# Layer 1's three input projections in passes of seven block products, with their weights split beforehand; one batch's decays broadcast by DMA

**Trace summary.** How to read it: one execution, slowest core, us unless ns; L and a number is a source line. 1 busy time by engine, 2 the same in 40 slices (tenths; PEclk the granted TensorE clock), 3 DMA queues, 4 the chain that set the end, 5 groups by cost and what they waited for, 6 DMA issues and landing times.

```text
span 1722.7 us, 19644 instructions
## 1 busy us (share of the span) xinstructions
PE 1654.5 (96%) x7500; PEld 1359.8 (79%) x7500; DVE 1018.9 (59%) x1383; ACT 653.7 (38%) x968; POOL 217.8 (13%) x175
## 2 busy tenths in 40 slices
PE   4599999999999999999999999999999999999995
PEld 2487878888878888888888888888888888888884
DVE  4988767777987777763438654436677212431234
ACT  4385653366533334332222322223322112433233
POOL 2300000020000000002212023200000221226220
PEclk9799999999999999999999999999999999999998
DMA  6234435531386677786567765458688111116212
GB/s 262 98 117 146 171 110 166 185 121 63 133 305 244 229 262 263 246 304 208 180 208 257 252 193 189 147 153 281 203 300 277 37 49 49 49 62 214 65 40 98
DMA packets 113884, 298.80 MB, mean 173 GB/s; under 512 B 11648, under 2 KB 28160, under 8 KB 113792
## 3 DMA queue, kind: packets, MB, share of 16 engines
q1 hardware_dynamic: 113264, 297.55, 50.7%
q10 hardware_dynamic: 528, 0.00, 0.0%
HBM read 217.82 MB, written 79.69 MB: 173 GB/s over the span
## 4 chain that ended last, share of the span: by engine, by line
PE 90%; DVE 5%; issue 2%; ACT 2%; POOL 1%; DMA 0%; DVEq 0%; SPq 0%; POOLq 0%; ACTq 0%
PE A L1422 22%; PE A L1424 21%; PE A L1423 21%; PE C L1424 7%; PE C L1422 7%; PE C L1423 7%; DVE st L987 1%; DVE hs L1049 1%; PE C L1447 1%; PE C L1440 1%; PE C L1494 0%; DVE xz L1000 0%; DVE wr_l L1124 0%; PE C L1478 0%; PE C L1559 0%
## 5 line engine op out<-in xcount | busy, mean ns | idle before, releaser
L1422 PE MATMUL A<-act_h,wr_h 128*128 128x512 f32 x788 | 310.4, 394 | 6.1 <-DVE stage L1223 2.9
L1424 PE MATMUL A<-act_h,wr_l 128*128 128x512 f32 x788 | 307.7, 390 | 0.0
L1423 PE MATMUL A<-act_l,wr_h 128*128 128x512 f32 x788 | 307.3, 390 | 0.0
L726 ACT ACTIVATE w_h<-wq 128x512 fp32r<-128x512 f32 x112 | 71.0, 634 | 412.5 <-PE C L1424 329.3
L713 ACT ACTIVATE wr_h<-raw 128x512 fp32r<-128x512 f32 x216 | 135.6, 630 | 220.6 <-PE A L1424 138.9
L1131 DVE TENSOR_TENSOR w_l<-wq,w_h 128x512 fp32r<-128x512 f32 x112 | 77.7, 694 | 220.0 <-ACT w_h L726 220.0
L1124 DVE TENSOR_TENSOR wr_l<-raw,wr_h 128x512 fp32r<-128x512 f32 x216 | 148.5, 688 | 74.0 <-ACT wr_h L713 72.5
L1422 PEld LDWEIGHTS A<-act_h,wr_h 128*128 128x128 f32 x788 | 148.4, 188 | 39.5 <-DVE stage L1223 3.3
L1422 PE MATMUL A<-w_h,hr_h 128*128 128x512 f32 x448 | 174.5, 389 | 0.7 <-DVE acc L1330 0.7
L1424 PE MATMUL A<-w_h,hr_l 128*128 128x512 f32 x448 | 174.3, 389 | 0.0
L1423 PE MATMUL A<-w_l,hr_h 128*128 128x512 f32 x448 | 174.3, 389 | 0.0
(11 more groups left out here) (197 smaller groups left out, 2504.6 us busy)
## 6 DMA issues: line engine op xcount, KB each, us to landing
h_raw<-left SPq DMA_DIRECT2D x112, 512.0 KB, 4.6
wq<-w SPq DMA_DIRECT2D x224, 256.0 KB, 3.1
raw<-slabs SPq DMA_DIRECT2D x96, 512.0 KB, 3.7
left<-stage SPq DMA_DIRECT2D x58, 512.0 KB, 3.8
a<-left SPq DMA_DIRECT2D x32, 512.0 KB, 7.2
left<-a SPq DMA_DIRECT2D x32, 512.0 KB, 6.8
left<-sa SPq DMA_DIRECT2D x16, 512.0 KB, 2.6
acc<-x_mid SPq DMA_DIRECT2D x16, 512.0 KB, 4.8
```

The costliest lines, as they stand in the source:

```text
L726: nc.scalar.activation(w2_h[:, u % RING, :], wq[u % 2][W_FROM[p]][:], ACT.Copy).then_inc(sem["w2h_ready"], 1)
L1422: nc.tensor.matmul(dst, hi, rhs_hi, start=first, stop=False, skip_group_check=onto)
L1423: nc.tensor.matmul(dst, hi, rhs_lo, start=False, stop=False, skip_group_check=onto)
L1424: return nc.tensor.matmul(dst, lo, rhs_hi, start=False, stop=last, skip_group_check=onto)
```

**Starting point.**

- median of three runs: 1724.56 us (1723.84 to 1724.58)
- the profiled execution's own time: 1724.55 us
- its span: 1722.7 us
- TensorE matmuls: 1654.5 us busy (96%), 7500 instructions
- VectorE: 1018.9 us busy (59%)
- ScalarE: 653.7 us busy (38%)
- GpSimd: 217.8 us busy (13%)
- chain that ended last: TensorE 90%, VectorE 5%, issue 2%, ScalarE 2%, GpSimd 1%
- DRAM read, written: 217.82 MB, 79.69 MB: 173 GB/s over the span
- granted TensorE clock, mean: 0.989

**Computes.**

```python
# layer 0, x: (2, 1024, 32, 32) f32
xn = ln(x, g_ssm, b_ssm)                              # over the last two axes
dt = softplus(einsum('bsrc,c->bsr', xn, w_dt) + b_dt)
log_a = dt * -exp(log_A);  cs = cumsum(log_a, axis=1)
M[b,t,j,r] = exp(cs[b,t,r] - cs[b,j,r]) for t >= j, else 0
ssm = einsum('btjr,bjrc->btrc', M, xn) + x            # the kernel runs it as a scan over t
fn  = ln(ssm, g_ffn, b_ffn).reshape(b, s, 1024)
x1  = ssm + gelu(fn @ W1 + bb1) @ W2 + bb2            # W1 1024 x 4096, W2 4096 x 1024

# layer 1, on x1 with 1024 channels and 32 x 32 positions
t, p, g = (einsum('oc,bchw->bohw', W, x1) for W in (Wt, Wp, Wg))   # each W 512 x 1024
att[b,k] = sum_n(alpha_k * p**k * g);   y = sum_k(att[b,k] * alpha_k * t**k),  k = 0, 1, 2
z   = einsum('oc,bchw->bohw', Wz, y)                  # Wz 1024 x 512
zn  = (z - mean(z)) * rsqrt(var(z) + eps)             # mean, var over all of a batch's z
out = zn * gn_w[c] + gn_b[c] + x1
```

**Change tried.** Layer 1's channels and output tiles are paired so that Wg, Wp and Wt make six units per pass (two tiles by two halves of the channels each), and seven passes of block products per batch, in the order P1, P2, P6, P5, P3, P7, P4, take the place of the eight blocks. A unit is 12 matmuls into one of six banks. The weights' seven combinations of each of the six pairs (42 items) and Wz's 8 items are formed and split into high and low parts once, on ScalarE and VectorE, beside units 9 to 79 of the FFN's second product, stored in DRAM (512 KB each), and loaded again for each batch through a ring of four; GpSimd no longer splits them. x1's combinations are formed in place on VectorE before each pass, so x1 of batch 1 is also written to DRAM, and read back at the end for the residual. g, p and t are collected in SBUF, the sums for att are taken from there, and y and z of the batches follow: batch 0's y beside batch 1's first passes, batch 1's y beside batch 0's z. Batch 1's decays are written to DRAM and broadcast back, four transfers to a tile, and the scan reads them from SBUF.

```diff
-SLABS = 4 * OT
-TILES_GP = 4 * OT
-TILES_T = TILES_GP + 2 * OT
-TILES = TILES_T + 2 * ST
-GP_ORDER = [(0, 0), (0, 1), (1, 0), (1, 1)]
+OFFSETS1 = [(0, 2), (1, 3), (4, 6), (5, 7), (8, 9), (10, 11)]
+PAIRS1 = len(OFFSETS1)
+G_PAIRS, P_PAIRS, T_PAIRS = (0, 2), (1, 3), (4, 5)
+UNITS1 = PRODUCTS * PAIRS1
+Z_SLAB = 3 * OT
+ITEM_ORDER = (P1, P2, P6, P4, P5, P7, P3)
+ITEMS = UNITS1 + ST
+ITEM_AT = [*range(9, 15), *range(17, 31), *range(33, 47), *range(64, 80)]
+WL_RING = 4
+PASS_POSTS = (P6, P5, P3, P7, P4)
+Y_AT = (3, 5, 7, 9)
+Y_Z = (4, 6, 8, 10)
 POOL_ADDS = (1, 3, 5)
...
+    split1 = nc.dram_tensor("split1", (ITEMS, P, 2, HALF), F32).ap()
+    raw1 = [at(f"raw1_{i}", (32 + 4 * i) * K, [P, ED]) for i in range(2)]
+    item_s = [at(f"item{i}", (188 + 4 * i) * K, [P, 2, HALF], F32R) for i in range(2)]
...
+    wl = [at(f"wl{i}", (32 + 4 * i) * K, [P, 2, HALF], F32R) for i in range(WL_RING)]
+    comb_h = [at(f"comb_h{i}", (136 + 16 * i) * K, [P, KH, HALF], F32R) for i in range(3)]
+    comb_l = [at(f"comb_l{i}", (144 + 16 * i) * K, [P, KH, HALF], F32R) for i in range(3)]
...
+    def item_of(n):
+        if n >= B * UNITS1:
+            return UNITS1 + (n - B * UNITS1) % ST
+        j, i = divmod(n, PAIRS1)
+        return PRODUCTS * i + ITEM_ORDER.index(pass1(j)[1])
...
+    def comb_source(j, k):
+        b, p = pass1(j)
+        return x1_block(b, *{P1: (k, 0), P6: (k, 0), P2: (k + KH, 0), P7: (k, 0), P5: (k, 1), P4: (k + KH, 1),
+                             P3: (k + KH, 0)}[p])
...
+            def store_item(e):
+                sp.wait_ge(sem["item_lo"], e + 1)
+                sp.dma_start(split1[e], item_s[e % 2][:].bitcast(F32)).then_inc(item_out[e % 2], 16)
+                if e < UNITS1:
+                    i, j = divmod(e, PRODUCTS)
+                    for h, last in enumerate((P5, P3)):
+                        if ITEM_ORDER[j] == last:
+                            load_raw1(h, OFFSETS1[i + 1][h] if i + 1 < PAIRS1 else Z_SLAB + h)
+                else:
+                    q, sub = divmod(e - UNITS1, 2)
+                    if sub and q < 2:
+                        load_raw1(q, Z_SLAB + q + 2)
...
+                    if s == DT_AT + 8:
+                        sp.wait_ge(sem["decay1_ready"], 1)
+                        for j in range(4):
+                            sp.dma_start(decays1[:, j * S // 4:(j + 1) * S // 4], dec[j * D:(j + 1) * D, 0, :])\
+                                .then_inc(sem["decay1_out"], 16)
                     for k in range(KT):
+                        if s == (DT_AT + 9 + k if k < 2 else BC_AT + K_STEP * (k - 2) + 2):
+                            if k == 0:
+                                sp.wait_ge(sem["decay1_out"], 64)
+                                sp.wait_ge(sem["c12_ready"], EARLY)
+                            elif k >= 2:
+                                sp.wait_ge(sem["scanned"], KT + k - 1)
+                            for i in range(RPT):
+                                sp.dma_start(decay_b[k % 2][i * D:(i + 1) * D, :],
+                                             decays1[RPT * k + i, :].partition_broadcast(D)).then_inc(decay_in[k % 2], 16)
...
+                if u - 3 in ITEM_AT:
+                    store_item(ITEM_AT.index(u - 3))
...
+            sp.wait_ge(sem["f2_done"], ST * UNITS2)
+            for n in range(2, WL_RING):
+                load_wl(n)
+            sp.wait_ge(sem["spilled2"], 16 * ST)
+            for st in range(ST):
+                sp.wait_ge(sem["f2_added"], f2_sum(PRODUCTS - 1, st))
+                sp.dma_start(x_mid[1][st], acc[1][:, st, :]).then_inc(sem["spilled2"], 16)
+            for n in range(WL_RING, B * (UNITS1 + ST)):
+                if n - WL_RING < B * UNITS1:
+                    sp.wait_ge(sem["l1_done"], n - WL_RING + 1)
+                else:
+                    sp.wait_ge(sem["z_done"], 2 * (n - WL_RING + 1 - B * UNITS1))
...
+            def high_item(e):
+                if e < UNITS1:
+                    i, p = e // PRODUCTS, ITEM_ORDER[e % PRODUCTS]
+                    if p in (P1, P2, P3):
+                        act.wait_ge(raw1_in[int(p == P3)], raw1_loaded(e))
+                    else:
+                        act.wait_ge(sem["item_sum"], 4 * i + {P7: 1, P6: 2, P4: 3, P5: 4}[p])
                 else:
-                    act.wait_ge(sem["w2l_ready"], UNITS2)
-                nc.scalar.activation(w1_hi[:, m % 2, :], raw1[:, m % 2, :], ACT.Copy).then_inc(sem["l1_hi"], 1)
+                    act.wait_ge(raw1_in[(e - UNITS1) // 2 % 2], raw1_loaded(e))
+                if e >= 2:
+                    act.wait_ge(item_out[e % 2], item_stored(e // 2))
+                nc.scalar.activation(item_part(e, 0), item_source(e), ACT.Copy).then_inc(sem["item_hi"], 1)
...
+            def high_comb(j, k):
+                b, p = pass1(j)
+                if j >= 3:
+                    act.wait_ge(sem["l1_done"], PAIRS1 * (j - 2))
+                if p in (P1, P2, P4):
+                    act.wait_ge(sem["f2_added"], f2_sum(PRODUCTS - 1 if b else 4, ST - 1))
+                else:
+                    act.wait_ge(sem[{P6: "fs2_ready", P7: "fs3_ready", P5: "fs1_ready", P3: "fs4_ready"}[p]],
+                                KH * (B + b) + k + 1)
+                nc.scalar.activation(comb_h[j % 3][:, k, :], comb_source(j, k), ACT.Copy).then_inc(sem["fa_hi"], 1)
...
-                nc.vector.tensor_tensor_scan(h, C[:, 0:2, :].rearrange("p a c -> p (a c)") if b else flat(pair(A, k)), h, 0.0,
+                nc.vector.tensor_tensor_scan(h, decay_b[k % 2][:] if b else flat(pair(A, k)), h, 0.0,
...
+            def low_item(e):
+                dve.wait_ge(sem["item_hi"], e + 1)
+                nc.vector.tensor_tensor(item_part(e, 1), item_source(e), item_part(e, 0).bitcast(F32), ALU.subtract)\
+                    .then_inc(sem["item_lo"], 1)
+                if e >= UNITS1:
+                    return
+                i, j = divmod(e, PRODUCTS)
+                qa, qb, qc, qd = (raw_quad(i, w) for w in (QA, QB, QC, QD))
+                dve.wait_ge(sem["item_lo"], e + 1)
+                if ITEM_ORDER[j] == P2:
+                    for h in range(2):
+                        dve.wait_ge(raw1_in[h], raw1_loaded(e))
+                    nc.vector.tensor_tensor(qb, qd, qb, ALU.subtract).then_inc(sem["item_sum"], 1)
+                    dve.wait_ge(sem["item_sum"], 4 * i + 1)
+                    nc.vector.tensor_tensor(qa, qb, qa, ALU.add).then_inc(sem["item_sum"], 1)
+                elif ITEM_ORDER[j] == P6:
+                    dve.wait_ge(sem["item_sum"], 4 * i + 2)
+                    nc.vector.tensor_tensor(qc, qc, qa, ALU.subtract).then_inc(sem["item_sum"], 1)
+                elif ITEM_ORDER[j] == P4:
+                    dve.wait_ge(sem["item_sum"], 4 * i + 3)
+                    nc.vector.tensor_tensor(qa, qd, qa, ALU.subtract).then_inc(sem["item_sum"], 1)
+            def low_comb(j, k):
+                dve.wait_ge(sem["fa_hi"], comb_at(j, k))
+                nc.vector.tensor_tensor(comb_l[j % 3][:, k, :], comb_source(j, k), comb_h[j % 3][:, k, :].bitcast(F32),
+                                        ALU.subtract).then_inc(sem["fa_lo"], 1)
...
+            def x1_sums(b, n, k):
+                done = KH * (B + b) + k + 1
+                a11_, a12_ = x1_block(b, k, 0), x1_block(b, k + KH, 0)
+                a21_, a22_ = x1_block(b, k, 1), x1_block(b, k + KH, 1)
+                if n == 1:
+                    dve.wait_ge(sem["spilled2"], 16 * ST * (b + 1))
+                    nc.vector.tensor_tensor(a21_, a21_, a22_, ALU.add).then_inc(sem["fs1_ready"], 1)
+                    dve.wait_ge(sem["fs1_ready"], done)
+                    dve.wait_ge(sem["fa_lo"], comb_at(PRODUCTS * b + ORDER2.index(P1), k))
+                    nc.vector.tensor_tensor(a11_, a21_, a11_, ALU.subtract).then_inc(sem["fs2_ready"], 1)
+                elif n == 4:
+                    dve.wait_ge(sem["fs2_ready"], done)
+                    dve.wait_ge(sem["fa_lo"], comb_at(PRODUCTS * b + ORDER2.index(P2), k))
+                    nc.vector.tensor_tensor(a12_, a12_, a11_, ALU.subtract).then_inc(sem["fs4_ready"], 1)
+                else:
+                    dve.wait_ge(sem["fs4_ready"], done)
+                    dve.wait_ge(sem["fa_lo"], comb_at(PRODUCTS * b + ORDER2.index(P6), k))
+                    nc.vector.tensor_tensor(a11_, a22_, a11_, ALU.subtract).then_inc(sem["fs3_ready"], 1)
+            def post(b, p, i):
+                bank = bank_1(i)
+                if p == P6:
+                    dve.wait_ge(sem["l1_act"], acted(b, P1, i))
+                    nc.vector.tensor_tensor(u1[i][:], bank, u1[i][:], ALU.add).then_inc(sem["l1_dve"], 1)
+                    return
+                slab, half, n = {P5: (1, 1, None), P3: (1, 0, 1), P7: (1, 1, 2), P4: (0, 1, 3)}[p]
+                dst = block_1(i, slab, half)
+                dve.wait_ge(sem["l1_dve"], posted(b, P5 if p == P7 else P6, i))
```

(168 more changed lines are left out.)

423 lines of the change are left out of this document (169 added, 254 removed).

**Estimate beforehand.** The prediction took TensorE to bound the kernel nearly everywhere. It summed 1724.6 - 39.5 (32.3 projections, 7.2 decays) + 6 (handover) + 4 (third pass) = 1695 us, range 1686 to 1709.

**After the run.** Change in run time: -0.83%.

The changed kernel takes 1710.40 us (median of four runs, 1706.88 to 1713.44) against 1724.57 us before: a ratio of 0.9917, 95% interval 0.9903 to 0.9931, so 14.2 us faster. The forecast was 1695 us with a range of 1686 to 1709; the direction held, the size did not.

What follows compares the result with a forecast made beforehand.

Steps and rivals of the forecast that it cites:

- projections in seven block products: Layer 1's three projections: 1008 matmuls instead of 1152, the 144 fewer at 0.224 us saving 32.3 us.
- The step on the decays: Between units of the first product: 32 matmuls of 512 columns that spread batch 1's decays go, saving 7.2 us.
- The step on the handover: Handover to layer 1: 5.8 MB take 17 us, four units cover 10.8 us, so TensorE waits about 6 us.
- The step on the third pass: FFN's third pass: transfers need about 368 GB/s, above 338, so some 14 units stretch, costing 4 us.
- The passes themselves: New passes: a unit lasts 2.7 us, VectorE keeps up, and weight loads ask for 195 GB/s.
- The slower kernel that the forecast names: VectorE and transfers overrun in third pass and 84 short units, handover wait doubled: about 1742 us; chance of slower 0.03.

**Why the forecast fell short.**

The forecast was a sum: 1724.6 us, less 32.3 for 144 matmuls of the projections, less 7.2 for the 32 matmuls that spread the decays, plus 6 for a wait at the handover to layer 1, plus 4 for a pass of the FFN whose transfers would be full; 1695 us. Measured was 1710.4 us. Term by term, the last four each from a run that takes away that term, the first from two traces:

| term | forecast | measured | by |
|---|---|---|---|
| projections in seven block products | -32.3 | -33.7 | layer 1 from 349.5 to 315.8 us, traces of before and of the kernel without the handover's wait |
| batch 1's decays by DMA | -7.2 | -3.6 | that part undone: 1714.0 us |
| handover | +6 | +8.5 | stores spread: 1701.9 us |
| items beside the third pass | +4 | +2.2 | moved to the fourth: 1708.2 us |
| the end, after the last matmul | 0 | +12.2 | batch 0's residual left out: 1698.2 us |
| sum | -29.5 | -14.4 | the whole change: -14.2 us |

Terms of 2 to 4 us are no surer than the runs' scatter of 3 to 6 us; that the sum closes so well is partly luck. The profiles say where the time went without that scatter. In the changed kernel's fastest run, against before, the FFN's second product begins 6.3 us sooner, lasts 1.7 us longer (612.1 for 610.4 us), layer 1 up to z's last k-step is 25.2 us shorter (324.35 for 349.52 us, the handover's loss in it), and the end from there is 12.2 us longer: 17.6 us less in all. In the seven profiles of the changed kernel and its variants layer 1 is 324.4 to 325.2 us with the stores in one lump and 315.8 with them spread. The end is 32.9 to 34.7 us wherever it was left as it was.

**The main cause: the end of the kernel was left out of the sum.** It holds 12.2 of the 15.4 us by which the forecast was short. The change moved batch 0's z behind all projections, so its residual additions, 2.4 us each on GpSimd, now run beside batch 1's z and past it. Their readbacks come through two buffers and queue behind 4.2 MB of another readback: GpSimd waited 19.3 us for one of them, 13.2 of them after it was issued. Behind the eight additions, in the same engine's program, stands a one-column power that the whole of batch 1's output depends on. Its input was there at 1677.1 us; it ran at 1689.1 us. With the additions left out it ran at once, and the kernel took 1698.2 us instead of 1710.4. The forecast has no term for anything after the last matmul, gives no reason for leaving it out, and does not name GpSimd, an engine that the change takes work from (13% busy before, 8% after). The other explanation, that batch 1's residual now has to come back from DRAM before its own additions, is refuted: with that readback kept, the end is 21.0 us long, against 20.7 before the change and 32.9 after. The Trainium skill ("PSUM — Partial Sum Buffer", section "Engine vs sequencer instructions") says that the queues of ScalarE, VectorE and GpSimd are strict FIFO. This trace agrees: the power's input was ready for 12.0 us and the power started only as the eighth addition ended.

**The step on the decays put the 7.2 us down whole.** It counted the matmuls removed and not the new dependence: store, broadcast, scan, transpose, which TensorE reaches two units after the transfers were issued. It waits about 2 us there, and in some runs the clock is 0.91 from 250 to 270 us (80 matmuls in these 20 us, 86 at clock 1.00 with the same wait, 98 with no wait). With that part undone the kernel took 1714.0 us: the part is worth 3.6 us. In five profiles of the same code the second product began 1.5 to 6.3 us sooner than before the change, 3.7 on average. With the scans one unit later the wait was down to 0.3 us and the second product began 7.2 us sooner, so in that profile the removed matmuls gave all that was forecast, where the wait and the lower clock behind it had taken half. The time of that kernel, 1708.5 us, was not clearly shorter, as its third pass lost 24 matmuls in the same profile.

**The step on the handover was right in its mechanism and short in size.** The fifth weight load did queue behind eight stores, and TensorE waited 6.6 us for it, 6 forecast. Not counted was what comes after a wait of that length: in the fastest run eight matmuls start up to 0.6 us apart, most of them 0.43, at 1.2 GHz, before the clock is back at 2.4, and the idle 6.6 us cost 8.5 in all. In the profiles of other runs with the same wait there were up to 13 such matmuls, and the loss was up to 9.3 us. With the stores spread over later loads wait and dip were gone and the kernel took 1701.9 us. That the wait itself came out as forecast is partly luck. The rate it was sized with, 338 GB/s, was too low as a full rate: 417 GB/s were moved from 1358 to 1364 us. At that rate the 5.8 MB would have taken 14 us and the wait would have been 3. What made up for it is mostly the start, which the forecast left out: from 1346 to 1350 us, with the first loads issued at 1348.0, 42 GB/s were moved, in the next 4 us 305. In all, the fifth load was there 17.5 us after the first of them was issued, 17 forecast. The Trainium skill ("Perfetto Trace Analysis", section "Roofline") gives about 435 GB/s as what a core's 16 DMA engines move together at most. The 417 GB/s measured at a share of 1.02 agree with it, and the 338 worked out from a share of 0.81 do not.

**The step on the third pass is not settled.** Forecast were 4 us, because its transfers would be full. With the items prepared beside the fourth pass the kernel took 1708.2 us, 2.2 less, which is within the scatter. The DMA share rose from 0.74 to 0.96 and VectorE's busy time from 81.4 to 94.9 us of 110, and 8 matmuls' time (1.8 us) was lost in the fastest run. The cost differs from profile to profile, from 0.4 to 5.4 us, and TensorE meets it as waits for VectorE's additions at the pass's end. VectorE in turn waited 3.5 us for blocks of W2 in that stretch, which it did not before.

**What scatters the runs stays open in part.** They lie 6.6 us apart, where the kernel before had 2.0 us between its four. The profiles of the changed kernel and its variants differ in two places: where the second product begins (734.8 to 741.3 us) and how long it lasts (610.8 to 615.8 us). Without the wait for the decays' broadcast, or with the items moved to the fourth pass, 4.8 us were left between runs, and with the decays' part undone 3.0 us. Four runs each are too few to tell these apart.

**The passes themselves ran as forecast.** VectorE was said to keep up with a unit of 2.7 us, and it did: 223 matmuls in 50 us in their midst, as before the change, at 190 GB/s of transfers. A matmul is worth slightly more than the 0.224 us of the forecast: successive ones start 0.227 us apart, since a window of 50 us also counts those that lie across its edges. So the 144 are worth 32.6 us, and 33.7 were measured.

The slower kernel that the forecast names, about 1742 us, does not follow from its own terms: 1724.6 - 39.5, with 84 units of 0.5 us, 10 us in the third pass and 12 at the handover, is 1749 us. Nothing of this kind was measured.

**What to carry to other kernels.**

When a change moves work to another stage, read each engine's program at the end of the kernel once more: an instruction of half a microsecond that all the output hangs on costs whatever stands in front of it, on an engine that is 8% busy too. A matmul removed is worth its time only if what replaces it lands earlier than the place where TensorE asks for it. And a wait of several us is to be counted with the slow matmuls behind it: here 6.6 us of waiting cost 8.5.

**What the runs showed of the hardware.**

- After the idle stretch of 6.6 us TensorE's next matmuls started 0.43 us apart (records of 0.63 us), at 1.2 GHz; idle stretch and slow matmuls together cost 8.5 us, up to 9.3 in the profiles of other runs. A wait of 2 us near 252 us left the granted clock of 250 to 270 us at 1.00 in two of the profiles and went with 0.91 in three others, with the same code there; with no such wait it was 1.00 in all three.
- The transfers moved 417 GB/s over 6 us of stores and loads together, at a share of 1.02, where 338 GB/s had been taken as full from a window with a share of 0.81 at 274 GB/s: rate divided by share was not the rate at a full share here.
